# Differential attention on one Trainium2 core: the causal clearing moves from VectorE to GpSimd, the recombination of the two streams from GpSimd to VectorE

## The chip, the cores and the metric

One core of one Trainium2 chip runs the whole program: a four-layer model in one launch. The metric is device time in microseconds (us), from the first to the last instruction of the core and the little around it. The engines are named as in the profile: PE is TensorE, DVE is VectorE, ACT is ScalarE, POOL is GpSimd, SP is SyncE.

## The reference, cut to what matters

Layer 2 of the model holds the attention that the change touches. For each of 8 sequences of 256 tokens, 16 heads of 8 columns and 2 streams:

```python
s1 = jnp.einsum('bhqd,bhkd->bhqk', q1, k1) * scale
s2 = jnp.einsum('bhqd,bhkd->bhqk', q2, k2) * scale
causal = jnp.triu(jnp.ones((S, S), bool), k=1)
s1 = jnp.where(causal, neg, s1)
s2 = jnp.where(causal, neg, s2)
a1 = jax.nn.softmax(s1, axis=-1)
a2 = jax.nn.softmax(s2, axis=-1)
attn = a1 - lam[None, :, None, None] * a2
out = jnp.einsum('bhqk,bhkd->bhqd', attn, v)
```

So a key later than its query has the weight 0. The kernel computes the exponentials of both streams, sets those later keys to zero, and multiplies by the values; the division by the sums, lambda and the norm come in the stage after it.

## The kernel before, in words

`differential_softmax` (line 1852) works in 64 units: 8 sequences, 2 streams, and in each 4 units (`GH` = 4) of 4 heads (`GROUPS` = 4). Four units that share sequence and stream are a round, so there are 16 rounds. Each engine has its own loop over units, and semaphores tie them together.

- PE runs iterations i. In iteration i it computes the scores of unit i+6 (lines 1936 to 1950), needed only for the row maxima; then `values` of unit i-2 (line 1986), the product of finished exponentials with the value columns; then `turned` of unit i (lines 1968 to 1973), the scores once more with keys on the partitions and the maxima taken off. At every fourth iteration `turn_rows` (line 1958) transposes the maxima of a round.
- Seven PSUM banks go round in a ring (`take_bank`, `wait_free`, lines 1908 to 1917). An iteration takes 8 of them, 4 for scores and 4 for turned scores, so the fourth bank of `turned(i)` is the first bank that `scores(i+6)` took in the same iteration: it is free only when DVE has reduced that bank. `open_banks` waits for all four before the first product.
- DVE takes the maxima of a unit's four banks (line 2053). After the fourth unit of a round come six small operations on the maxima (lines 2059 to 2068). Ahead of unit w, `mask(w-8)` (line 2040, two instructions of 128x512) clears the later keys of unit w-8 by a product with a table of ones and zeros.
- ACT computes the exponentials (line 2018) into `pt`, a ring of 3 units; at every fourth unit it saves the round's products (`save`, line 2024) into `raw`, a ring of 2.
- POOL prepares the masked queries 8 units ahead (`prepare_q`, line 2079), the value columns (`prepare_v`, line 2088), and after each round runs `combine` (lines 2098 to 2104): four products of 128x256 with a column of ones and zeros, a wait, and two sums, which put the two halves of `raw` where the next stage reads them.

The waits that matter for the order: `values(w)` waits for `masked`, `save(r)` for `o_ready` of two rounds before, `combine(r)` for `o_stored` of its round, `mask(w)` for the four exponentials of its unit, and the next stage for the end of all queues.

Of the kernel before, what the change touches and what calls it, by code (L numbers as in the profile page):

```python
# [27 lines left out]
ALU = mybir.AluOpType  # L28
# [3 lines left out]
P = 128  # L32
D = 128
BATCH, SEQ = 8, 256
# [19 lines left out]
GROUPS = 4  # L54
GH = HEADS // GROUPS
# [82 lines left out]
CONST_AT, _ = constants()  # L138
# [1701 lines left out]
def differential_attention(core):  # L1840


    w = lambda name: core.w(2, name)
    v = core.s
    rope = core.big_b[:, 0:4 * TOK].rearrange("p (a t) -> p a t", a=4)
    items = [(w(m)[:, s * P:(s + 1) * P], w(bias)[:, s:s + 1]) for m, bias in (("wq", "bq"), ("wk", "bk")) for s in range(2)]
    rotated_projections(core, "difp", 2, items, rope, w("wv"), core.row(P, P), v, core.c("turn2"))
    differential_softmax(core, rope, v)
    differential_output(core, rope)


def differential_softmax(core, rope, v):
# [22 lines left out]
    STREAMS, LEAD, RING = 2, 6, 7  # L1875
    UNITS = BATCH * STREAMS * GH
    ROUNDS = BATCH * STREAMS
    Q_RING, P_RING = 8, 3
    LARGEST, MASK_LAG = 3e38, 8
    W3 = 3 * P  # L1880
    O_BANK = 7
    area = Area(core)
# [2 lines left out]
    pt = area.take(P_RING, GROUPS, W3)  # L1885
    maxima = area.take(2, GH, GROUPS, 3)
    by_row = area.take(2, 2, P)
    raw = area.take(2, 2 * SEQ)
    part = area.take(2, 2 * SEQ)
# [8 lines left out]
    def place(w):  # L1898

        return w // (STREAMS * GH), w // GH % STREAMS, w % GH  # L1900
# [18 lines left out]
    with nc.Block() as block:  # L1919

        @block.sync
        def _(sp):
            core.loaded["f2"] = core.lasting_sem("loaded_f2")
            sp.dma_start(core.big_a[:, 0:SLOTS], core.dram["phi_w"]).then_inc(core.loaded["f2"], 16)
            sp.dma_start(core.big_a[:, SLOTS:SLOTS + NX * P], core.dram["expert_w"]).then_inc(core.loaded["f2"], 16)
# [107 lines left out]

        @block.vector
        def _(dve):
            def mask(w):
                dve.wait_ge(exp_ready, (w + 1) * GROUPS)
                a = pt[:, w % P_RING]
                for at in (slice(0, P), slice(SEQ, W3)):
                    ins = dve.scalar_tensor_tensor(a[:, :, at], a[:, :, at], LARGEST, core.c("causal_kq").unsqueeze(1).broadcast_to([P, GROUPS, P]),  # L2040
                                                   ALU.min, ALU.mult)
                ins.then_inc(masked, 1)

            dve.wait_ge(zeroed, 1)
            for w in range(UNITS):
                b, s, j = place(w)
                m = maxima[:, w // GH % 2]
                if w >= MASK_LAG:
                    mask(w - MASK_LAG)
                for g in range(GROUPS):  # L2050
                    n = w * GROUPS + g + 1
                    dve.wait_ge(score_ready, n)
                    dve.tensor_reduce(m[:, j, g, :], ps[:, banks_of["score", n], 0:W3].rearrange("p (a k) -> p a k", a=3), AX.X, ALU.max,  # L2053
                                      negate=True).then_inc(max_ready, 1)
                if j < GH - 1:
                    continue
                r = w // GH
                dve.wait_ge(max_ready, (w + 1) * GROUPS)
                dve.tensor_tensor(m[:, :, :, 1:2], m[:, :, :, 1:2], m[:, :, :, 2:3], ALU.min).then_inc(max_step, 1)
                dve.wait_ge(max_step, r * 2 + 1)  # L2060
                dve.tensor_copy(high, m[:, :, :, 0:2]).then_inc(max_step, 1)
                dve.wait_ge(max_step, r * 2 + 2)
                if r >= 2:
                    dve.wait_ge(rows_turned, r - 1)
                to = by_row[:, r % 2].rearrange("p q (g m) -> p q g m", m=GP)
                for q in range(2):
                    dve.tensor_copy(to[:, q, :, 0:GH].rearrange("p g j -> p j g"), high[:, :, :, q])
                    ins = dve.tensor_tensor(to[:, q, :, GH:2 * GH].rearrange("p g j -> p j g"), m[:, :, :, q], high[:, :, :, q], ALU.subtract)
                ins.then_inc(rows_ready, 1)
            for w in range(UNITS - MASK_LAG, UNITS):  # L2070
                mask(w)

        @block.gpsimd
        def _(pool):
            def prepare_q(w):
                b, s, j = place(w)
                if w >= Q_RING:
                    pool.wait_ge(turned_ready, (w - Q_RING + 1) * GROUPS)
                pool.tensor_tensor(qm[:, w % Q_RING, :], rope[:, s, b * SEQ:(b + 1) * SEQ], core.c("headscale")[:, j:j + 1].broadcast_to([P, SEQ]),  # L2079
                                   ALU.mult).then_inc(q_ready, 1)  # L2080

            def prepare_v(b):
                if b >= 2:
                    pool.wait_ge(values_ready, (b - 1) * STREAMS * GH)
                for k in range(2):
                    to = vq[:, b % 2 * 2 + k].rearrange("p (g j) m -> p g (j m)", j=GH).rearrange("p g (n d) -> p g n d", d=HD)[:, :, ::GH + 1, :]
                    at = b * SEQ + k * P
                    ins = pool.tensor_copy(to, v[:, at:at + P].rearrange("p (g j d) -> p g j d", g=GROUPS, d=HD))
                ins.then_inc(vq_ready, 1)

            def combine(r):
                b, s, _ = place(r * GH)
                pool.wait_ge(o_stored, r + 1)
                a, c = raw[:, r % 2, 0:SEQ], raw[:, r % 2, SEQ:2 * SEQ]
                first, second = part[:, r % 2, 0:SEQ], part[:, r % 2, SEQ:2 * SEQ]
                half = lambda n: core.c("halves")[:, n:n + 1]
                at = slice(b * SEQ, (b + 1) * SEQ)
                pool.tensor_scalar(first, a, half(0), None, ALU.mult)
                pool.tensor_scalar(rope[:, s, at], c, half(1), None, ALU.mult)
                pool.tensor_scalar(second, a, half(1), None, ALU.mult)  # L2100
                pool.tensor_scalar(rope[:, STREAMS + s, at], c, half(0), None, ALU.mult).then_inc(part_ready, 1)
                pool.wait_ge(part_ready, r + 1)
                pool.tensor_tensor(rope[:, s, at], rope[:, s, at], first, ALU.add)
                pool.tensor_tensor(rope[:, STREAMS + s, at], rope[:, STREAMS + s, at], second, ALU.add).then_inc(o_ready, 1)

            pool.memset(by_row, 0.0)
            pool.memset(vq, 0.0).then_inc(zeroed, 1)
            pool.wait_ge(zeroed, 1)
            for j, at in enumerate((2 * HD, 2 * HD + 1, 0, 1)):
                pool.memset(vq.rearrange("p b (g j) m -> p (b g) j m", j=GH)[:, :, j, at:at + 1], 1.0)  # L2110
            for w in range(Q_RING):
                prepare_q(w)
                if w == 0:
                    prepare_v(0)
            prepare_v(1)
            for t in range(UNITS + 2):
                if t + Q_RING < UNITS:
                    prepare_q(t + Q_RING)
                if t % GH == 1 and t >= GH:
                    combine(t // GH - 1)  # L2120
                if t % (STREAMS * GH) == 1 and t > 1 and t // (STREAMS * GH) + 1 < BATCH:
                    prepare_v(t // (STREAMS * GH) + 1)

# [930 lines left out]
```

## Time and profile before

| | |
|---|---|
| Time, median of 3 runs (lowest to highest) | 1629.31 us (1627.63 to 1633.74) |
| Profiled execution, its own time | 1630.52 us |
| Its span, first to last instruction | 1628.7 us |
| Mean granted TensorE clock over the span | 0.862 |
| Busy over the span | PE 72%, DVE 58%, POOL 43%, ACT 39% |
| The stage of the change | about 747 to 1020 us of the span |

The span is one execution of the program under the hardware profiler. A busy share over the whole span averages some twenty stages, so it says little about one of them; the rows further down are therefore taken from stretches inside the stage. In the timeline, a row gives the start in us from the span's start, the time that the row covers, the engine, the line of the kernel, the operation, the tiles written and read with their shape, how many instructions are merged in it, and in brackets how long the engine had stood idle before and what released it.

### The profile page before, as it was taken

Reading aid. Unit: us, or ns where it says so; the run is one execution under the profiler, and the core shown is the slowest. Engines: PE = TensorE matmul, PEld = TensorE weight load, DVE = VectorE, ACT = ScalarE, POOL = GpSimd, SP = SyncE. Lnnn points to the kernel's source line nnn. Section 1 sums busy time; section 2 is a strip of 40 time slices with the busy share of each in tenths; the row PEclk is TensorE's granted clock in tenths of the full one; section 3 lists DMA queues with packets and bytes.
Section 4 is the critical chain, followed back from the end, with each engine's and each line's share of the span. In section 5 each row is a group of like instructions: output and inputs, shape, how many; then the busy total and the mean of one; then the engine's idle time right before and its main releaser. Section 6 shows DMA issues by size and latency. Waiting matters only on the chain. (4 is left out here: it accounts for less than half of the span.)

```text
span 1628.7 us, 22347 instructions
## 1 busy us (share of the span) xinstructions
PE 1176.3 (72%) x8632; PEld 796.5 (49%) x8632; DVE 942.1 (58%) x1539; ACT 633.9 (39%) x1192; POOL 693.9 (43%) x607
## 2 busy tenths in 40 slices
PE   3225869965588688667888896788888658747764
PEld 2114648854465477533555554633333337534554
DVE  1775953322665211247999996459889839336222
ACT  4004123314277344251444445145565550326221
POOL 0016522331244266234566655229777817121162
PEclk8557999987689799878999999579899979959998
DMA  3911011010001355303000000001111118000242
GB/s 109 365 58 46 1 47 36 25 59 18 1 21 35 105 174 163 98 0 130 3 2 2 2 2 2 1 1 78 78 78 78 78 77 346 26 19 14 65 124 90
DMA packets 49581, 107.99 MB, mean 66 GB/s; under 512 B 6147, under 2 KB 35715, under 8 KB 44326
## 3 DMA queue, kind: packets, MB, share of 16 engines
q1 hardware_dynamic: 38838, 74.65, 12.9%
q0 software_dynamic: 10640, 31.93, 5.8%
q8 instruction: 69, 1.13, 0.3%
q14 instruction: 34, 0.28, 0.1%
HBM read 75.92 MB, written 40.32 MB: 71 GB/s over the span
## 5 line engine op out<-in xcount | busy, mean ns | idle before, releaser
L2018 ACT ACTIVATE work<-banks 128x384 f32<-128x384 f32 x256 | 104.9, 496 | 114.2 <-PE banks L1973 114.0
L359 POOL DMA_INDIRECT slots<-work,slot_of x80 | 78.3, 979 | 157.4 <-SPq L389 68.8
L2053 DVE TENSOR_REDUCE work<-banks 128x3 f32<-128x384 f32 x256 | 124.5, 550 | 22.9 <-PE banks L1950 22.0
L1338 PE MATMUL banks<-work 128*128 128x256 f32 x296 | 78.9, 414 | 40.2 <-DMA work<-in_l_rows,work 39.1
L2040 DVE SCALAR_TENSOR_TENSOR work<-work,const 128x512 f32<-128x512 f32 x128 | 96.1, 792 | 7.3 <-ACT work L2018 7.3
L2079 POOL TENSOR_TENSOR work<-big_b,const 128x256 f32<-128x256 f32 x64 | 51.2, 804 | 100.5 <-PE banks L1973 100.5
L1430 POOL DMA_INDIRECT choice_out<-work x74 | 71.7, 969 | 49.5 <-DVE work L1401 30.0
L2564 POOL TENSOR_TENSOR work<-work 128x2048 f32<-128x2048 f32 x16 | 72.7, 4544 | 27.8 <-DVE work L2530 27.8
L1338 PEld LDWEIGHTS banks<-work 128*128 128x128 f32 x296 | 57.6, 205 | 53.1 <-issue 33.0
L1140 DVE TENSOR_TENSOR work<-work,banks 128x384 f32<-128x384 f32 x64 | 31.2, 488 | 86.9 <-PE banks L1075 74.7
L1157 POOL DMA_INDIRECT choice_out<-work x40 | 38.3, 959 | 92.2 <-DVE work L1132 82.4
L2407 PE MATMUL banks<-big_a,xn 128*128 128x512 f32 x128 | 76.6, 682 | 0.0
L2416 PE MATMUL banks<-const,work 128*128 128x128 f32 x256 | 41.4, 330 | 46.2 <-ACT work L2473 46.2
L1986 PE MATMUL banks<-work 128*32 128x256 f32 (+1 forms) x1024 | 54.9, 331 | 24.5 <-DVE work L2040 23.5
L1398 DVE TENSOR_TENSOR work<-banks,work 128x256 f32<-128x256 f32 x23 | 9.8, 425 | 101.4 <-PE banks L1346 101.4
L2465 ACT ACTIVATE work<-banks 128x512 f32<-128x512 f32 x64 | 38.0, 597 | 74.3 <-PE banks L2407 74.2
L2416 PEld LDWEIGHTS banks<-const,work 128*128 128x128 f32 x256 | 37.0, 173 | 59.4 <-ACT work L2473 59.4
L1936 PE MATMUL banks<-masked_bf,ident_bf 128*128 128x256 bf16 x256 | 55.4, 285 | 14.8 <-POOL work L2079 6.1
L2570 POOL TENSOR_TENSOR work<-work 128x2048 f32<-128x2048 f32 x16 | 58.3, 3644 | 16.5 <-DVE work L2541 16.5
L1704 DVE TENSOR_TENSOR work<-work,const 128x512 f32<-128x512 f32 x64 | 41.9, 697 | 34.3 <-ACT work L1650 34.3
L1346 PEld LDWEIGHTS banks<-work 128*128 128x128 f32 x480 | 60.5, 195 | 2.2
L1650 ACT ACTIVATE work<-banks 128x384 f32<-128x384 f32 x128 | 53.9, 548 | 19.2 <-PE banks L1575 19.0
(453 smaller groups left out, 3182.0 us busy)
## 6 DMA issues: line engine op xcount, KB each, us to landing
combine<-big_b SPq DMA_DIRECT2D x16, 1024.0 KB, 3.8
big_a<-combine SPq DMA_DIRECT2D x12, 1024.0 KB, 6.9
work<-choice_out SPq DMA_DIRECT2D x20, 256.0 KB, 4.4
work<-slots SPq DMA_DIRECT2D x37, 130.0 KB, 3.4
big_a<-in_expert_w SPq DMA_DIRECT2D x1, 4096.0 KB, 15.0
big_b<-combine SPq DMA_DIRECT2D x4, 1024.0 KB, 6.8
slots<-in_empty SPq DMA_DIRECT2D x1, 2990.0 KB, 27.9
slots<-in_empty SPq DMA_DIRECT2D x1, 2600.0 KB, 11.0
```

Source lines behind the costliest of these rows:

```text
L359: return pool.indirect_dma_start(core.dram[f"slots{layer}"], bass.IndirectOffsetOnAxis(ap=core.slot_of[:, n:n + 1], axis=0), core.rows_sen ...
L1338: pe.matmul(pair(m)[:, h, :], lhsT=w1[:, m % RING, h, :], rhs=x_t[:, m % 2, :], start=True, stop=True).then_inc(in_ready, 1)
L1346: mm = pe.matmul(ps[:, OUT_BANK + m % 2, s * D:(s + 1) * D], lhsT=hid[:, m % 2, at:at + P], rhs=w2[:, m % RING, h, :], start=(h == 0 and s ...
L1430: pool.indirect_dma_start(choice_out, bass.IndirectOffsetOnAxis(ap=to, axis=0), y[:, m % LONG, s * D:(s + 1) * D], None).then_inc(y_sent[m ...
L1936: pe.matmul(diagonal(bank), lhsT=core.ident_bf[:], rhs=core.masked_bf[:].unsqueeze(1).broadcast_to([P, 2, P]), start=True, stop=False, ski ...
L2018: act.activation(pt[:, w % P_RING, g, :], ps[:, banks_of["turned", n], 0:W3], ACT.Exp).then_inc(exp_ready, 1)
L2040: ins = dve.scalar_tensor_tensor(a[:, :, at], a[:, :, at], LARGEST, core.c("causal_kq").unsqueeze(1).broadcast_to([P, GROUPS, P]), ALU.min ...
L2053: dve.tensor_reduce(m[:, j, g, :], ps[:, banks_of["score", n], 0:W3].rearrange("p (a k) -> p a k", a=3), AX.X, ALU.max, negate=True).then_ ...
L2407: pe.matmul(ps[:, bank, :], lhsT=core.xn[:, m * P:(m + 1) * P], rhs=phi[:, part(c)], start=False, stop=True).then_inc(logit_ready, 1)
L2416: mm = pe.transpose(ps[:, bank, b * P:(b + 1) * P], logit[:, n % RING, at:at + P], core.c("ident"))
L2564: pool.tensor_tensor(a, a, per_slot(m2[:, m % 2]), ALU.subtract).then_inc(d2_ready, 1)
L2570: pool.tensor_tensor(a, a, per_expert(r1[:, n % 2]), ALU.mult).then_inc(disp_ready, 1)
```

## The change

The two pieces of work swap engines. `mask(w)` is now issued by POOL, right after `prepare_q(w + 8)`, as two affine selections of 128x512 that keep an element where query minus key is not negative and write 0.0 elsewhere; it no longer lags 8 units. `combine(r)` is now issued by DVE with the same six instructions, ahead of the maxima of unit w = 4r + 12 (`COMBINE_LAG` = 12); the rounds that are left follow behind the last unit.

```diff
--- before.py
+++ after.py
@@ -1876,7 +1876,7 @@
     UNITS = BATCH * STREAMS * GH
     ROUNDS = BATCH * STREAMS
     Q_RING, P_RING = 8, 3
-    LARGEST, MASK_LAG = 3e38, 8
+    COMBINE_LAG = 12
     W3 = 3 * P
     O_BANK = 7
     area = Area(core)
@@ -2033,20 +2033,27 @@
 
         @block.vector
         def _(dve):
-            def mask(w):
-                dve.wait_ge(exp_ready, (w + 1) * GROUPS)
-                a = pt[:, w % P_RING]
-                for at in (slice(0, P), slice(SEQ, W3)):
-                    ins = dve.scalar_tensor_tensor(a[:, :, at], a[:, :, at], LARGEST, core.c("causal_kq").unsqueeze(1).broadcast_to([P, GROUPS, P]),
-                                                   ALU.min, ALU.mult)
-                ins.then_inc(masked, 1)
+            def combine(r):
+                b, s, _ = place(r * GH)
+                dve.wait_ge(o_stored, r + 1)
+                a, c = raw[:, r % 2, 0:SEQ], raw[:, r % 2, SEQ:2 * SEQ]
+                first, second = part[:, r % 2, 0:SEQ], part[:, r % 2, SEQ:2 * SEQ]
+                half = lambda n: core.c("halves")[:, n:n + 1]
+                at = slice(b * SEQ, (b + 1) * SEQ)
+                dve.tensor_scalar(first, a, half(0), None, ALU.mult)
+                dve.tensor_scalar(rope[:, s, at], c, half(1), None, ALU.mult)
+                dve.tensor_scalar(second, a, half(1), None, ALU.mult)
+                dve.tensor_scalar(rope[:, STREAMS + s, at], c, half(0), None, ALU.mult).then_inc(part_ready, 1)
+                dve.wait_ge(part_ready, r + 1)
+                dve.tensor_tensor(rope[:, s, at], rope[:, s, at], first, ALU.add)
+                dve.tensor_tensor(rope[:, STREAMS + s, at], rope[:, STREAMS + s, at], second, ALU.add).then_inc(o_ready, 1)
 
             dve.wait_ge(zeroed, 1)
             for w in range(UNITS):
                 b, s, j = place(w)
                 m = maxima[:, w // GH % 2]
-                if w >= MASK_LAG:
-                    mask(w - MASK_LAG)
+                if w >= COMBINE_LAG and w % GH == 0:
+                    combine((w - COMBINE_LAG) // GH)
                 for g in range(GROUPS):
                     n = w * GROUPS + g + 1
                     dve.wait_ge(score_ready, n)
@@ -2067,8 +2074,8 @@
                     dve.tensor_copy(to[:, q, :, 0:GH].rearrange("p g j -> p j g"), high[:, :, :, q])
                     ins = dve.tensor_tensor(to[:, q, :, GH:2 * GH].rearrange("p g j -> p j g"), m[:, :, :, q], high[:, :, :, q], ALU.subtract)
                 ins.then_inc(rows_ready, 1)
-            for w in range(UNITS - MASK_LAG, UNITS):
-                mask(w)
+            for r in range((UNITS - COMBINE_LAG) // GH, ROUNDS):
+                combine(r)
 
         @block.gpsimd
         def _(pool):
@@ -2088,20 +2095,12 @@
                     ins = pool.tensor_copy(to, v[:, at:at + P].rearrange("p (g j d) -> p g j d", g=GROUPS, d=HD))
                 ins.then_inc(vq_ready, 1)
 
-            def combine(r):
-                b, s, _ = place(r * GH)
-                pool.wait_ge(o_stored, r + 1)
-                a, c = raw[:, r % 2, 0:SEQ], raw[:, r % 2, SEQ:2 * SEQ]
-                first, second = part[:, r % 2, 0:SEQ], part[:, r % 2, SEQ:2 * SEQ]
-                half = lambda n: core.c("halves")[:, n:n + 1]
-                at = slice(b * SEQ, (b + 1) * SEQ)
-                pool.tensor_scalar(first, a, half(0), None, ALU.mult)
-                pool.tensor_scalar(rope[:, s, at], c, half(1), None, ALU.mult)
-                pool.tensor_scalar(second, a, half(1), None, ALU.mult)
-                pool.tensor_scalar(rope[:, STREAMS + s, at], c, half(0), None, ALU.mult).then_inc(part_ready, 1)
-                pool.wait_ge(part_ready, r + 1)
-                pool.tensor_tensor(rope[:, s, at], rope[:, s, at], first, ALU.add)
-                pool.tensor_tensor(rope[:, STREAMS + s, at], rope[:, STREAMS + s, at], second, ALU.add).then_inc(o_ready, 1)
+            def mask(w):
+                pool.wait_ge(exp_ready, (w + 1) * GROUPS)
+                for at in (slice(0, P), slice(SEQ, W3)):
+                    a = pt[:, w % P_RING, :, at]
+                    ins = pool.affine_select(a, a, [[0, GROUPS], [1, P]], ALU.is_ge, 0.0, base=0, channel_multiplier=-1)
+                ins.then_inc(masked, 1)
 
             pool.memset(by_row, 0.0)
             pool.memset(vq, 0.0).then_inc(zeroed, 1)
@@ -2116,8 +2115,8 @@
             for t in range(UNITS + 2):
                 if t + Q_RING < UNITS:
                     prepare_q(t + Q_RING)
-                if t % GH == 1 and t >= GH:
-                    combine(t // GH - 1)
+                if t < UNITS:
+                    mask(t)
                 if t % (STREAMS * GH) == 1 and t > 1 and t // (STREAMS * GH) + 1 < BATCH:
                     prepare_v(t // (STREAMS * GH) + 1)
 
```

## Rows read from the trace of the kernel before

**Rows 1.** Busy time in a stretch: us, then busy us (count) per engine, PEclk, DMA.

```profile
850.00:900.00 50.00, 44.38 (x718) 27.13 (x717) 46.66 (x99) 24.74 (x62) 30.43 (x34) 1.00 0.01 2
```

**Rows 2.** Waits of 800 to 950 us: who for whom, total us, times, longest.

```profile
PE banks L1986 <- DVE work L2040: 11.3, 10, 1.1
```

**Rows 3.** Timeline of PE in an iteration behind a round's end.

```profile
867.95 0.61 PE L1950 MATMUL banks<-big_b,work 32*128 32x256 f32 x8
869.70 0.86 PE L1986 MATMUL banks<-work 128*32 128x256 f32 x16 [1.14 <-DVE work L2040]
870.49 0.34 PE L1968 MATMUL banks<-work,select_bf 32*128 32x384 bf16 x4
```

**Rows 4.** Timeline of DVE in the same stretch.

```profile
866.98 0.18 DVE L2059 TENSOR_TENSOR work<-work 128x16 f32<-128x16 f32 x1
...
867.71 0.41 DVE L2067 CAST work<-work 128x16 f32<-128x16 bf16 x1
...
868.27 1.28 DVE L2040 SCALAR_TENSOR_TENSOR work<-work,const 128x512 f32<-128x512 f32 x2
869.48 1.94 DVE L2053 TENSOR_REDUCE work<-banks 128x3 f32<-128x384 f32 x4
```

**Rows 5.** Timeline of PE and DVE in the first iterations, before any mask.

```profile
769.95 1.95 DVE L2053 TENSOR_REDUCE work<-banks 128x3 f32<-128x384 f32 x4 [1.58 <-PE banks L1950]
770.76 0.34 PE L1968 MATMUL banks<-work,select_bf 32*128 32x384 bf16 x4 [0.83 <-DVE work L2053]
...
771.93 0.18 DVE L2059 TENSOR_TENSOR work<-work 128x16 f32<-128x16 f32 x1
...
773.00 1.29 DVE L2040 SCALAR_TENSOR_TENSOR work<-work,const 128x512 f32<-128x512 f32 x2
```

**Rows 6.** Timeline of ACT up to the iteration of rows 3.

```profile
863.28 1.64 ACT L2018 ACTIVATE work<-banks 128x384 f32<-128x384 f32 x4 [1.98 <-PE banks L1973]
865.92 0.60 ACT L2024 ACTIVATE work<-banks 128x512 f32<-128x512 f32 x1 [1.01 <-PE banks L1986]
866.87 1.64 ACT L2018 ACTIVATE work<-banks 128x384 f32<-128x384 f32 x4 [0.35 <-PE banks L1973]
```

**Rows 7.** DVE prices: a group by line and form, and two neighbours in the timeline.

```profile
L2911 DVE TENSOR_SCALAR work<-work 128x256 f32<-128x256 f32 x8 | 2.8, 347 | 0.0
...
174.17 0.42 DVE L620 TENSOR_TENSOR work<-work,const 128x256 f32<-128x256 f32 x1
174.50 0.42 DVE L621 TENSOR_TENSOR work<-work,const 128x256 f32<-128x256 f32 x1
```

**Rows 8.** POOL prices: groups by line and form, busy us, mean ns, idle before.

```profile
L1813 POOL TENSOR_TENSOR work<-work,const 128x512 f32<-128x512 f32 x16 | 20.3, 1268 | 54.5 <-ACT work L1805 54.5
...
L2098 POOL TENSOR_SCALAR work<-work,const 128x256 f32<-128x256 f32 x16 | 15.2, 951 | 14.1 <-ACT work L2024 14.1
...
L2226 POOL COPY work<-work 128x512 f32<-128x512 f32 x4 | 2.5, 613 | 12.6 <-DVE work L2198 12.6
```

**Rows 9.** Timeline: POOL and DVE instructions that run alone and that meet.

```profile
858.10 0.61 POOL L2079 TENSOR_TENSOR work<-big_b,const 128x256 f32<-128x256 f32 x1
...
863.24 1.70 DVE L2040 SCALAR_TENSOR_TENSOR work<-work,const 128x512 f32<-128x512 f32 x2
863.39 1.01 POOL L2079 TENSOR_TENSOR work<-big_b,const 128x256 f32<-128x256 f32 x1 [2.59 <-PE banks L1973]
...
162.84 1.27 DVE L623 TENSOR_TENSOR work<-work,const 128x256 f32<-128x256 f32 x1
```

**Rows 10.** Timeline of the end of the stage.

```profile
996.60 0.86 PE L1986 MATMUL banks<-work 128*32 128x256 f32 x16 [2.70 <-DVE work L2040]
...
1010.01 1.83 DVE L2040 SCALAR_TENSOR_TENSOR work<-work,const 128x512 f32<-128x512 f32 x2 [1.38 <-ACT work L2018]
...
1015.26 0.92 POOL L2098 TENSOR_SCALAR work<-work,const 128x256 f32<-128x256 f32 x1 [2.83 <-ACT work L2024]
...
1019.64 0.72 POOL L2104 TENSOR_TENSOR big_b<-big_b,work 128x256 f32<-128x256 f32 x1
```

## The prediction, made before the change was run

> **What bounds the stage now.** I read the busy time by stretch first. In the stage the granted clock is 1.00, so PE runs at its 2.4 GHz level, and in 50 us DVE is busy for 46.66, PE for 44.38, POOL for 30.43 and ACT for 24.74 [rows 1]. DVE and PE are both near full, so next I asked the waits which of them holds the other. Over 150 us PE stands still in `values` for 11.3 us, in ten waits of about 1.1 us, each released by a DVE mask [rows 2]. The timeline shows where they lie. PE ends the scores at 867.95 + 0.61 = 868.56, could start `values` there, and starts at 869.70; `turned` follows 0.79 later, at 870.49 [rows 3]. DVE shows why: at the end of a round it runs the six small operations from 866.98 to 868.27, and only then the two masks that PE waits for [rows 4]. This happens once a round, in the iteration behind the small operations. In the other three iterations PE stands still only briefly.
>
> So the change can take at most about 1.1 us from each round in the steady part. But on DVE, at exactly that place, `combine` takes the masks' turn: at w = 12, 16, ... 60, ahead of the maxima of that unit. That is 13 places.
>
> **What stands behind `combine` on DVE.** The maxima of unit w are behind it, and `turned` of the same PE iteration needs the bank that the first of them frees. The trace shows this wait alone at the stage's start, where no mask exists yet: DVE starts the maxima at 769.95 and PE's `turned`, 0.83 us idle for it, starts at 770.76, that is 0.81 later [rows 5]. So with the masks gone, `turned` starts at 868.56 + 0.79 = 869.35 or at 0.81 behind the start of the maxima, whichever is later.
>
> **When `combine` starts.** The small operations begin at 866.98. Without POOL's products beside them they take 773.00 - 771.93 = 1.07 us instead of 1.29; in the later round one cast took 0.41 beside such a product [rows 4, 5]. So `combine` starts at 868.05. Its wait for the saved products costs nothing: ACT's save ends at 865.92 + 0.60 = 866.52 [rows 6].
>
> **What `combine` takes on DVE.** A DVE product of 128x256 with a column is recorded with 0.347, and two-input operations recorded with 0.42 start 0.33 apart, so a record runs 0.09 beyond the next start [rows 7]. Four products take 4 x 0.26, the wait inside `combine` 0.09, and two sums 2 x 0.33: 1.79 us, if nothing disturbs them. The maxima then start at 869.84 and `turned` at 870.65. Before it started at 870.49. **The wait removed returns as another, 0.16 longer**: the 1.14 us of the mask go, and 1.30 us of the bank come, at the same iteration of each round.
>
> **What POOL does meanwhile.** No row shows an affine selection. Below it is bounded by the copy of 128x512, one input and one output like it, at 0.61; the nearest two-input row of that size is 1.27; and the slowest kind, a product with a column, is 0.95 for half the elements, so 1.90 [rows 8]. It cannot cost less than nothing, since each is an instruction of its own. I take 0.61, the row of the same size, with one tensor input and no table. Two of them after ACT's exponentials are hidden from PE: the exponentials of the unit that PE consumes at 868.56 end at 863.28 + 1.64 = 864.92 [rows 6], leaving 3.6 us for 1.22. POOL's sum per unit is 1.22 and the masked queries' 0.61 [rows 9], 1.83 of some 3.6 us. Behind the mask on POOL's queue stands only the next masked query, prepared 8 units ahead.
>
> **The collision.** The exponentials of the unit in hand end at 866.87 + 1.64 = 868.51 [rows 6], in the middle of `combine` (868.05 to 869.84), so POOL's two selections begin there. What a meeting costs is in rows 9: a POOL product that takes 0.61 alone took 1.01 among DVE's masks, and the pair of masks 1.70 instead of 1.28 [rows 4, 9]. So POOL got between the two and held DVE up by 0.42. Two selections of the same 0.61 hold `combine` up by 2 x 0.42 = 0.84. By the Trainium skill (SBUF — State Buffer, section Who interferes with whom) the engine that starts second stands still until the other's instruction has ended; the row gives 0.42 of 0.61, less than that, and by the page's rule the sum below would be the one of the second rival.
>
> **The sum**, against the profiled execution (1630.5 us, of it 1628.7 span):
> - 13 rounds, each 0.16 + 0.84 = 1.00 us longer: +13.0.
> - The first round's boundary with masks (w = 8) has no `combine` yet: its wait of about 1.1 goes: -1.1.
> - After the last scores DVE's masks no longer lag: the wait of 2.70 at 996.60 goes [rows 10]: -2.7.
> - In the last units the path is exponentials, mask, values. A pair of selections (1.22) is about a pair of DVE masks (1.28), but one pair there took 1.83 beside POOL's `combine` [rows 10]: -0.5.
> - The last `combine` is on the path. On POOL it ran from 1015.26 to 1019.64 + 0.72, 5.1 us [rows 10]; on DVE 1.8: -3.3.
>
> Together +5.4 us: 1635.9 for the profiled execution. The median of the runs is 1.2 lower, so 1634.7, and I say **1635 us**. No wait for `o_ready` appears: DVE ends a round's `combine` before ACT saves into the same half of `raw`, two rounds later. DMA queues issue nothing different.
>
> **Rivals.**
> 1. *The selection is slow* (slower). With the two-input price of 1.27 a DVE sum that meets such an instruction takes 1.27 instead of 0.42, 0.85 more [rows 9]; twice that is 1.70, so 13 x 1.86 = 24.2, less the 7.6 of gains, and in the last eight units, where each second `values` waits for a mask, 4 x 1.3 = 5: +22, 1651 us. It decides from about 0.7 us an instruction on. For it speaks that the selection also counts and compares; against it that it reads one tensor. At the outer bound of 1.90 the hold would be 1.90 - 0.19 = 1.7 each, 13 x 3.6 = 46, and 10 at the end: +49, 1678 us. Chances 0.22 and 0.03.
> 2. *POOL holds the shared way to SBUF for its whole instruction*: 2 x 0.61 = 1.22 a round, 13 x 1.38 = 17.9, less 7.6: +10.3, 1639.6 us. A DVE sum that took 1.27 beside a long POOL product [rows 9] speaks for it, the 0.42 against. Chance 0.2.
> 3. *The two do not meet*, or DVE's six run through while POOL stands still: 13 x 0.16 - 7.6 = -5.5, 1624 us. For it: the exponentials end only 0.46 us after `combine` starts. Against: `combine` has a wait inside, at which POOL gets in. Chance 0.12.
> 4. *DVE's relief reaches PE* (faster): were the bank's wait absent, 14 waits of 1.1 and 6.5 at the end go, -22, 1607 us. It needs `combine` within 0.5 us (869.35 - 0.81 - 868.05), and the six take 1.79. Chance 0.05.
>
> My own case has 0.38. By its bounds it reaches from about 1 us to 8 us slower.
>
> **The numbers.** A measurement of this kernel can tell about 0.5%, 8.1 us, from no change. Faster by more: rival 4 and the edge of rival 3, 0.08. Slower by more: rivals 1 and 2, 0.45. Between: my case and most of rival 3, 0.47. The range from rival 3's 1623 to just above rival 1's price, 1654, leaves out rival 4, the outer bound of 1.90, and some of the spread.
>
> **What the changed profile would show.** The waits of `values` for a mask should be gone from the steady part, and PE should stand at line 1968 for line 2053, some 2 us in one iteration of each round. DVE's busy time in 50 us should fall well under 46, with PE no fuller than 44. The six DVE instructions should span 2.6 us; 1.8 means that nothing met, over 3.5 that the selection is slow. The selection's rows give its price directly. The last `combine` should take about 2 us. I am wrong if line 1986 still waits for the mask outside the last units, or if `turned` does not wait for the maxima.

## The result, and the profile after

The changed kernel takes 1637.18 us (median of 8 runs, 1633.93 to 1639.62), the kernel before in the same comparison 1626.95 us (8 runs, 1623.31 to 1633.74). The ratio is 1.0058, with a 95% interval of 1.0039 to 1.0077: slower by 0.58%, about 9.4 us. The profiled execution took 1638.81 us with a span of 1637.1.

The rest of the program differs from one execution to the next, by up to 11 us among the profiles of this document (1347.8 to 1358.5 us). So below I also compare the length of the stage alone, from PE's first score product (line 1936) to its first product of the next stage: 270.2 us before, 279.5 after, 9.3 longer. The length of an iteration is measured from one start of `turned` (line 1968) to the next.

The busy time by stretch answers to [rows 1]:

```profile
850.00:900.00 50.00, 41.86 (x657) 25.59 (x656) 32.70 (x82) 22.60 (x57) 23.06 (x38) 0.97 0.01 2
```

DVE fell from 46.66 to 32.70 us of 50, as it should when the larger of the two jobs leaves it. PE did not gain by it: 41.86 instead of 44.38. So PE waits more although the fullest engine was relieved. The waits of 800 to 950 us, which answer to [rows 2], say for whom:

```profile
PE banks L1968 <- DVE work L2060: 18.7, 9, 2.1
```

A row gives who waits for whom, the total in us, the times and the longest. Line 2060 is the maxima (line 2053 before). Ten waits of 1.1 us for the mask have become nine of 2.1 us for the maxima. The timeline of one such place answers to [rows 3], [rows 4] and [rows 6]:

```profile
853.40 1.64 ACT L2018 ACTIVATE work<-banks 128x384 f32<-128x384 f32 x4 [0.45 <-PE banks L1973]
...
854.57 0.35 DVE L2043 TENSOR_SCALAR work<-work,const 128x256 f32<-128x256 f32 x1
854.83 0.35 DVE L2044 TENSOR_SCALAR big_b<-work,const 128x256 f32<-128x256 f32 x1
...
855.03 0.86 PE L1986 MATMUL banks<-work 128*32 128x256 f32 x16
855.09 0.35 DVE L2045 TENSOR_SCALAR work<-work,const 128x256 f32<-128x256 f32 x1
855.11 1.46 POOL L2102 TENSOR_SCALAR_AFFINE_SELECT work<-work 128x512 f32<-128x512 f32 x2 [0.95 <-ACT work L2018]
855.36 0.72 DVE L2046 TENSOR_SCALAR big_b<-work,const 128x256 f32<-128x256 f32 x1
856.11 0.73 DVE L2048 TENSOR_TENSOR big_b<-big_b,work 128x256 f32<-128x256 f32 x1
856.77 0.41 DVE L2049 TENSOR_TENSOR big_b<-big_b,work 128x256 f32<-128x256 f32 x1
857.11 1.94 DVE L2060 TENSOR_REDUCE work<-banks 128x3 f32<-128x384 f32 x4
...
857.91 0.34 PE L1968 MATMUL banks<-work,select_bf 32*128 32x384 bf16 x4 [2.02 <-DVE work L2060]
```

Read it from the end. PE starts the turned scores at 857.91, 0.80 behind the maxima's start at 857.11, after 2.02 us idle. The maxima stand behind the six instructions of the recombination, which begin at 854.57 and take 2.54 us. The first three run at their own length. ACT ends the exponentials at 855.04, POOL begins its two selections at 855.11, and the fourth product takes 0.72 instead of 0.35, the first sum 0.73 instead of 0.42; POOL's two selections are held up as well and take 1.46 instead of 1.22. At 855.03 PE went straight into `values`, so the mask no longer holds it.

One thing in the table of stretches is not in the waits: a granted clock of 0.97 where it was 1.00. Cut finer, around another round:

```profile
804.00:806.00 2.00, 0.26 (x12) 0.00 (x0) 1.97 (x4) 0.00 (x0) 1.80 (x4) 1.00 0.00 0
806.00:808.00 2.00, 1.63 (x20) 1.41 (x20) 1.51 (x4) 0.00 (x0) 0.00 (x0) 0.59 0.00 0
808.00:810.00 2.00, 2.00 (x22) 1.26 (x22) 0.00 (x0) 1.78 (x6) 0.68 (x2) 0.56 0.00 0
810.00:812.00 2.00, 1.79 (x44) 1.04 (x40) 1.39 (x3) 0.31 (x2) 1.16 (x2) 1.00 0.00 0
```

PE, idle until 806.37, then works at a granted clock of 0.59 and 0.56 up to about 810, close to the lower of its two levels (1.2 and 2.4 GHz). The same products show it in PE's timeline, first in that stretch, then in the next iteration:

```profile
806.65 1.09 PE L1971 MATMUL banks<-work,big_b 32*128 32x256 f32 x8
...
811.74 0.61 PE L1971 MATMUL banks<-work,big_b 32*128 32x256 f32 x8
```

This happens in 3 of the 13 rounds. The iteration behind the wait is then 5.21, 4.96 or 5.02 us long instead of 3.98.

The end of the stage, which answers to [rows 10]:

```profile
1008.25 1.56 POOL L2102 TENSOR_SCALAR_AFFINE_SELECT work<-work 128x512 f32<-128x512 f32 x2 [2.38 <-ACT work L2018]
...
1009.87 0.86 PE L1986 MATMUL banks<-work 128*32 128x256 f32 x16 [1.21 <-POOL work L2102]
...
1026.30 0.35 DVE L2043 TENSOR_SCALAR work<-work,const 128x256 f32<-128x256 f32 x1 [8.08 <-ACT work L2024]
...
1027.81 0.42 DVE L2049 TENSOR_TENSOR big_b<-big_b,work 128x256 f32<-128x256 f32 x1
```

The last recombination runs from 1026.30 to 1028.23, 1.93 us instead of 5.1. The wait of 2.70 for DVE's late masks is gone, but a wait of 1.21 for POOL's selections has come.

### The profile page after: what moved, and what is told of

It reads as the page before. It is cut to its first block and busy times, and to the rows that moved or that the text cites. A ratio compares the mean times of both kernels' runs of the same rounds, so it can differ in the third digit from the quotient of the medians.

```text
span 1637.1 us, 22348 instructions
## 1 busy us (share of the span) xinstructions
PE 1183.1 (72%) x8632; PEld 802.5 (49%) x8632; DVE 886.4 (54%) x1507; ACT 633.9 (39%) x1192; POOL 665.6 (41%) x639
## 5 line engine op out<-in xcount | busy, mean ns | idle before, releaser
L2102 POOL TENSOR_SCALAR_AFFINE_SELECT work<-work 128x512 f32<-128x512 f32 x128 | 81.6, 660 | 66.2 <-ACT work L2018 66.2
L2086 POOL TENSOR_TENSOR work<-big_b,const 128x256 f32<-128x256 f32 x64 | 39.4, 619 | 82.8 <-PE banks L1973 82.8
L1346 PE MATMUL banks<-work 128*128 128x128 f32 x480 | 60.1, 277 | 0.0
```

What stands on the lines that cost most here:

```text
L1346: mm = pe.matmul(ps[:, OUT_BANK + m % 2, s * D:(s + 1) * D], lhsT=hid[:, m % 2, at:at + P], rhs=w2[:, m % RING, h, :], start=(h == 0 and s ...
L2102: ins = pool.affine_select(a, a, [[0, GROUPS], [1, P]], ALU.is_ge, 0.0, base=0, channel_multiplier=-1)
```

## The experiments

The theory is the prediction's: the maxima queue behind the recombination, PE needs the bank that they free, and the meeting with POOL's selections lengthens the recombination. Against it stand rival A, that the meeting is the whole cost, and rival B, that POOL's masks come too late for PE. Times are medians; the ratio is to the kernel before on the same chip. Edits are against the changed kernel unless said otherwise, and `...` marks what is cut.

| run | us | ratio, 95% interval | stage, us |
|---|---|---|---|
| changed kernel | 1637.18 | 1.0058 (1.0039 to 1.0077) | 279.5 |
| e1, the two kept apart | 1621.44 | 0.9976 (0.9958 to 0.9994) | 266.5 |
| e2, recombination left out | 1606.32 | 0.9869 (0.9845 to 0.9894) | 247.5 |
| e3, recombination behind the maxima | 1611.19 | 0.9897 (0.9872 to 0.9923) | 256.5 |
| e4, recombination split | 1603.37 | 0.9851 (0.9823 to 0.988) | 249.7 |
| e5, mask moved alone | 1628.31 | 1.0017 (0.999 to 1.0044) | 274.6 |
| e6, recombination moved alone | 1646.22 | 1.0116 (1.0093 to 1.0139) | 294.1 |
| e7, changed kernel once more | 1634.51 | one run | 279.3 |

**e1: POOL waits until the recombination is done.** Only in the unit where they meet:

```diff
                 pool.wait_ge(exp_ready, (w + 1) * GROUPS)
+                if w % GH == 1 and GH < w <= UNITS - COMBINE_LAG + 1:
+                    pool.wait_ge(o_ready, w // GH)
```

> POOL's mask of the unit that meets the recombination waits until DVE has ended the recombination, so the two no longer meet. Theory (maxima queue behind the recombination, PE's turned scores wait for the bank they free, and the meeting adds to it): the six DVE instructions go from 2.5 to 1.8 us, PE's wait at line 1968 from 2.02 to about 1.3 us in each of 13 rounds, so 13 x 0.75 = 10 us less than the changed kernel, up to 13 less if the stretches of lowered clock go too: 1624 to 1628 us, a ratio to the kernel before of 0.998 to 1.001. Rival A (the meeting is all of the cost): the wait goes altogether, 26 us less. Rival B (POOL's mask comes too late for PE): the added wait on POOL makes values wait, and the time rises.

A kernel with one wait more is, by the two ratios, 0.8% faster than the changed one, and a little faster than the kernel before. That is just under the expected range: the stage lost 13.0 us, where 10 to 13 were expected. The timeline of DVE, POOL and PE shows why:

```profile
848.86 0.35 DVE L2043 TENSOR_SCALAR work<-work,const 128x256 f32<-128x256 f32 x1
...
850.71 1.94 DVE L2060 TENSOR_REDUCE work<-banks 128x3 f32<-128x384 f32 x4
850.92 1.22 POOL L2104 TENSOR_SCALAR_AFFINE_SELECT work<-work 128x512 f32<-128x512 f32 x2 [2.47 <-DVE big_b L2049]
851.51 0.35 PE L1968 MATMUL banks<-work,select_bf 32*128 32x384 bf16 x4 [1.34 <-DVE work L2060]
```

The recombination takes 850.71 - 848.86 = 1.85 us instead of 2.54, so the meeting costs 0.69. PE's wait is 1.34 instead of 2.02. POOL stands still for 2.47 us instead of 0.95, and in the steady part no `values` waits for its masks. The iteration behind a round takes 4.89 instead of 5.57 to 5.67, some 9.4 us in 13 rounds. Of the other 3.6 us, 3.2 are the lowered clock: it is granted at 1.00 from 760 to 1000 us here. Rival A falls, since 1.34 of the wait stays without any meeting; rival B falls, since holding POOL back by 1.5 us cost PE nothing.

**e2: no recombination.** It leaves out the recombination, but for one copied column:

```diff
-                dve.tensor_scalar(first, a, half(0), None, ALU.mult)
...
+                dve.tensor_copy(part[:, r % 2, 0:1], raw[:, r % 2, 0:1]).then_inc(o_ready, 1)
```

> The recombination of the streams is left out, but for one copy of a single column that keeps the semaphores; masks on POOL as in the changed kernel. Theory: nothing stands ahead of the maxima but the small operations, the wait at line 1968 is gone, a round takes 14.8 us instead of 16.8, the clock stays up, and the last recombination (1.9 us) goes too: about 30 us less than the changed kernel, 1606 us, ratio to the kernel before 0.987. Rival B (POOL's masks bound PE): a round stays over 16 us.

The rounds are as the theory has it; that the time agrees to the us as well is in part luck, since the other stages differ by more from one execution to the next. PE's waits at line 1968 are gone from the steady part, every iteration of the steady part takes 3.6 us or, with the transposes of a round, 3.98, and in the busy time by stretch PE is nearly full at the full clock:

```profile
850.00:900.00 50.00, 47.40 (x756) 28.84 (x756) 28.90 (x74) 26.49 (x67) 25.48 (x44) 1.00 0.01 3
```

The masks on POOL are the same as in the changed kernel, so they bound nothing in the steady part.

**e3: the recombination behind the maxima.**

```diff
-                if w >= COMBINE_LAG and w % GH == 0:
-                    combine((w - COMBINE_LAG) // GH)
                 for g in range(GROUPS):
...
                                       negate=True).then_inc(max_ready, 1)
+                if w >= COMBINE_LAG and w % GH == 0:
+                    combine((w - COMBINE_LAG) // GH)
```

> The recombination stands behind the maxima of the same unit instead of ahead of them, whole. Theory: the wait of 2.02 at line 1968 goes from that iteration; the recombination begins some 2.5 us later and fills DVE's idle time of about 2 us ahead of the next unit's maxima, overruns it by 0 to 1 us where it meets POOL, so the next iteration waits 0 to 1 us: 13 to 25 us less than the changed kernel, and the lowered clock gone: 1610 to 1623 us, ratio 0.989 to 0.997. Rival A (the meeting alone) and rival B (POOL): no more than 10 us gained.

The same instructions stand behind the loop of the maxima instead of ahead of it: 1.6% less than the changed kernel, by the two ratios. The wait moves to the next iteration and is smaller:

```profile
851.02 0.68 POOL L2086 TENSOR_TENSOR work<-big_b,const 128x256 f32<-128x256 f32 x1 [0.78 <-PE banks L1973]
851.15 0.70 DVE L2044 TENSOR_SCALAR big_b<-work,const 128x256 f32<-128x256 f32 x1
...
852.61 1.49 POOL L2102 TENSOR_SCALAR_AFFINE_SELECT work<-work 128x512 f32<-128x512 f32 x2 [0.91 <-ACT work L2018]
852.75 0.85 DVE L2049 TENSOR_TENSOR big_b<-big_b,work 128x256 f32<-128x256 f32 x1
853.53 1.94 DVE L2058 TENSOR_REDUCE work<-banks 128x3 f32<-128x384 f32 x4
...
854.42 0.34 PE L1968 MATMUL banks<-work,select_bf 32*128 32x384 bf16 x4 [0.65 <-DVE work L2058]
```

It now meets POOL twice, once the masked query (0.70 instead of 0.35) and once the selection (0.85 instead of 0.42), and still PE waits only 0.65 us here and 0.56 or 0.57 in the other rounds. So where the recombination stands counts for more than whom it meets.

**e4: the recombination in two halves**, each one product of each half, a wait and a sum:

```diff
-                if w >= COMBINE_LAG and w % GH == 0:
-                    combine((w - COMBINE_LAG) // GH)
...
+                if w >= COMBINE_LAG and w % GH < 2:
+                    combine((w - COMBINE_LAG) // GH, w % GH)
```

The two added lines stand behind the maxima.

> The recombination is cut into two halves of three instructions (about 0.95 us each), one behind the maxima of the round's first unit and one behind those of its second. Theory: each half fits into DVE's idle time of 1.6 to 2 us behind the maxima even where it meets POOL, no wait at line 1968 in the steady part, rounds of 14.8 us: some 28 us less than the changed kernel, 1608 us, ratio to the kernel before 0.988, faster than both. Rival A or B: over 1620 us.

This version beats both: 1.5% less than the kernel before. Its time is 5 us below the expected one. The stage explains only part of that: it is 29.8 us shorter than the changed kernel's, where some 28 were expected, and the other stages, which this edit does not touch, were 6 us shorter in its profiled execution. A half lies like this, in the timeline of DVE and PE:

```profile
857.61 0.71 DVE L2044 TENSOR_SCALAR big_b<-work,const 128x256 f32<-128x256 f32 x1
...
858.35 0.42 DVE L2046 TENSOR_TENSOR big_b<-big_b,work 128x256 f32<-128x256 f32 x1
858.83 0.61 PE L1950 MATMUL banks<-big_b,work 32*128 32x256 f32 x8
...
859.46 1.95 DVE L2057 TENSOR_REDUCE work<-banks 128x3 f32<-128x384 f32 x4 [0.69 <-PE banks L1950]
```

The half meets POOL's masked query, ends at 858.77, and DVE then waits 0.69 us for PE's scores. The meeting has become free because DVE has time there.

**e5: the mask alone**, the recombination staying on POOL:

```diff
                 if t < UNITS:
                     mask(t)
+                if t % GH == 1 and t >= GH:
+                    combine(t // GH - 1)
...
```

`combine` is defined on POOL again, and DVE's calls of it are gone.

> Only one half of the change: POOL clears the exponentials, and POOL still recombines the streams, behind the mask of that unit. Theory: DVE has nothing ahead of the maxima any more, so no wait at line 1968; instead POOL's queue is late, since the 5.1 us of the recombination stand ahead of the next masked query and the next mask: the scores of one unit in each round wait about 1.2 us for line 2086, a round takes about 16.0 us against 15.9 before and 16.8 changed, and with the end of the stage gained by 1 to 3 us the total is 1622 to 1630 us, ratio to the kernel before 0.997 to 1.003. Rival B (POOL's masks themselves are too slow for PE): ratio over 1.01.

The ratio is within what was expected, and the interval takes in 1. The place of the wait was right as well, in the timeline of POOL and PE:

```profile
851.37 0.73 POOL L2099 TENSOR_TENSOR big_b<-big_b,work 128x256 f32<-128x256 f32 x1
852.06 0.62 POOL L2067 TENSOR_TENSOR work<-big_b,const 128x256 f32<-128x256 f32 x1
...
852.73 0.61 PE L1936 MATMUL banks<-masked_bf,ident_bf 128*128 128x256 bf16 x4 [1.15 <-POOL work L2067]
```

POOL's next masked query (line 2067 here) stands behind the recombination, and PE stands for it, 1.15 us here and 1.5 to 1.6 in every second round. The gain expected at the end of the stage did not come: near its end one iteration takes 6.36 us, in which `values` waits 4.47 for POOL's mask, and the stage is 4.4 us longer than before. So the time, equal to before, hides a stage that is not.

**e6: the recombination alone**, with DVE still masking ahead of it; the edit is against the kernel before:

```diff
                     mask(w - MASK_LAG)
+                if w >= COMBINE_LAG and w % GH == 0:
+                    combine((w - COMBINE_LAG) // GH)
...
```

> Only the other half: DVE recombines the streams at the same place, and DVE still clears the exponentials by its product, ahead of the recombination. Theory: the maxima behind both start 1.4 us later than in the kernel before, a round takes 17.3 us, 13 x 1.4 = 18 us, some of the last recombination gained back (3 us) and 0 to 4 us of lowered clock: ratio to the kernel before 1.009 to 1.013. Rival A (only the meeting with POOL's selection costs): without selections on POOL it would be no slower than before.

1.2% slower, as the theory says and rival A does not. There is no selection on POOL at all, the six instructions take 1.84 us, and PE waits twice in the same iteration:

```profile
852.21 0.86 PE L1986 MATMUL banks<-work 128*32 128x256 f32 x16 [0.90 <-DVE work L2040]
...
853.82 1.94 DVE L2070 TENSOR_REDUCE work<-banks 128x3 f32<-128x384 f32 x4
854.63 0.34 PE L1968 MATMUL banks<-work,select_bf 32*128 32x384 bf16 x4 [1.56 <-DVE work L2070]
```

**e7: the changed kernel once more.**

> The changed kernel once more, one look. If the lowered clock comes from PE's standing still for 2 us in each round, stretches of it appear again in the stage, in some of the 13 rounds, each making one iteration about 1 us longer; if it was chance, none appear.

Again three rounds of the 13 have an iteration of 5.02, 5.04 and 5.08 us instead of 3.98, the same three (the second, sixth and tenth), and the clock of 850 to 900 us is 0.97:

```profile
850.00:900.00 50.00, 41.98 (x666) 25.86 (x662) 32.63 (x78) 21.53 (x54) 23.02 (x37) 0.97 0.01 2
```

## Why the prediction came out as it did

Its mechanism is what the trace shows: PE waits for the maxima behind the recombination, and the meeting with POOL lengthens that. It did not have the size of the loss. The sum was 5.4 us slower and the bounds of its own case ended at 8; the runs are 9.4 us slower and the stage 9.3 longer. Against the sum, the lowered clock added 3.2 us, the last units 1.4 and two smaller terms 0.6 together, while the 13 rounds came out 1.0 shorter than forecast and the other iterations some 0.3.

That the time, 1637, lies so close to the 1635 that was named is in part luck. The forecast started from a median of 1629.3 us for the kernel before, that of three runs; over eight it is 1626.95. The measured loss lies in the class that the prediction gave to its rivals 1 and 2, and its total is as close to rival 2's 1639.6 as to its own. Only the parts tell the cases apart.

- **The wait changes its name.** PE's wait for the mask went and a wait for the maxima came at the same iteration of each round: right, by the waits after, and by e2, which takes the wait away. That it comes back longer by itself, by 0.16: 0.20 in e1, where nothing meets (1.34 instead of 1.14).
- **The recombination on DVE**, 1.79 us undisturbed: e1 shows 1.85. **The meeting**, 0.84: 0.75 in the trace after, 0.69 by e1. Each selection held DVE up by about 0.35 of its 0.61.
- **The price of a selection**, 0.61, taken from the copy of the same size: two take 1.22 where nothing disturbs them (850.92 in e1). Rival 1, the slow selection, falls with that.
- **The round**, 1.00 longer: 0.93 (the iteration behind a round's end 5.57 to 5.67 against 4.69), 12.0 us instead of 13.0.
- **The first round with masks**, -1.1: -0.9. **The late masks after the last scores**, -2.7: -2.7.
- **The last units**, -0.5: +0.9. This term had the wrong sign. While PE waited 2.70 us before, DVE masked two units at one go, so the next `values` found its mask made. Without that wait, unit 57's mask came 1.21 too late. Of that 0.3 is another meeting: 1.56 instead of 1.22 beside the recombination of an earlier round, and in e2, where there is none, that iteration takes 3.03 instead of 3.37.
- **The last recombination**, -3.3: -2.9, since it took 1.93 on DVE.
- **The clock** is what the prediction did not have. It read 1.00 in the stage before and left it there, without a reason given. Three rounds lost 1.0 to 1.2 us each at the lowered clock, 3.2 in all.

The term of the last units rests on these rows of the kernel before: DVE masks two units in one stretch, and the second `values` follows without a wait.

```profile
995.18 2.69 DVE L2040 SCALAR_TENSOR_TENSOR work<-work,const 128x512 f32<-128x512 f32 x4
...
998.68 0.86 PE L1986 MATMUL banks<-work 128*32 128x256 f32 x16
```

Rival 2, a hold over the whole selection, would have cost 1.22 a round; e1 shows 0.69. By the Trainium skill (SBUF — State Buffer, section Who interferes with whom) whoever issues first gets the ports that DVE and GpSimd share for the whole instruction, and the other is blocked. The direction agrees with these runs; the length does not, about 0.35 of 0.61 us, and here the measured one decides. Rival 3, that the two do not meet, is refuted by the timeline. Rival 4 had the right price for a condition that this kernel does not meet: it gave -22 us if nothing delayed the maxima, and e4, in which nothing does, has a stage 20.5 us shorter.

The relief of DVE was real, then. In the steady part the change gave PE nothing of it, because it put the smaller job in the one place of the round where PE waits for DVE.

What stays open: why the clock falls in every fourth round and not in all. It goes with the longer standstills: it fell in both executions of the changed kernel, in one round of e6, whose two waits add up to 2.5 us, and in no round of e1 (1.34 us) and e3 (0.65 us at most). But the length of the standstill alone does not decide it. In the 13 rounds of the changed kernel the clock fell only behind waits of 2.11 or 2.12 us, never behind those of 2.02, and three of the six longer ones kept it at 1.00. The kernel before kept it through a wait of 2.70 us:

```profile
994.00:996.00 2.00, 0.00 (x0) 0.00 (x0) 1.90 (x9) 1.61 (x4) 2.00 (x3) 1.00 0.00 0
996.00:998.00 2.00, 1.40 (x29) 1.07 (x33) 1.86 (x3) 0.00 (x0) 2.00 (x2) 1.00 0.04 8
```

No run changed the standstill and nothing else, so the cause of these 3.2 us is not shown.

## What to carry to other kernels

When work moves between engines, don't ask only whether the busiest engine becomes less busy; ask what is queued behind the moved work at its new place, and who waits for that. Here 2 us of work ahead of a bank's release cost more than taking the larger job of masking off the same engine gave back, and the same work behind the release, in two pieces that fit the idle time, made PE wait nowhere in the steady part. Where two engines hold each other up, a wait that keeps them apart can be faster than none, if the one that waits has time.

## What the runs showed of the hardware that was not expected

- Behind a standstill of PE of 2.12 us the granted clock was 0.59 and 0.56 in the round shown, and the same 3 of the 13 rounds were longer by 1.0 to 1.2 us in both executions of the changed kernel; behind one of 2.70 us in the kernel before it stayed at 1.00.
- A POOL selection of 128x512 takes 0.61 us, as much as a copy, which the prediction had only assumed, while a POOL product with a column of one value per partition takes 0.92 for half as many elements.
- A DVE product of 128x256 takes 0.35 us alone and 0.70 to 0.72 when it meets a POOL instruction; a sum 0.42 alone and 0.73 to 0.85. The maxima, read from PSUM, took 1.94 to 1.95 for four, beside POOL's selections too (850.71 and 850.92 in e1).
